# Late weight slabs one unit later in the first feed-forward group, norms copied by ScalarE

**Trace summary.** One profiled execution on the slowest core, in us unless ns is written; L12 is line 12 of the kernel. 1 busy time (PEld: TensorE's weight loads), 2 busy tenths in 40 slices (PEclk: granted clock), 3 DMA queues, 4 the chain that ended last, 5 costly groups with the idle time before them and its releaser, 6 DMA issues.

```text
span 417.7 us, 6242 instructions
## 1 busy us (share of the span) xinstructions
PE 385.2 (92%) x1946; PEld 188.8 (45%) x1946; DVE 229.8 (55%) x501; ACT 186.8 (45%) x298; POOL 149.3 (36%) x178
## 2 busy tenths in 40 slices
PE   3768899999999998989999999999999999999991
PEld 2535545455555543434444444444444444444440
DVE  5778799888885676888325222225222225222234
ACT  4584557678887661875332222222222222222220
POOL 2447179878799874110102600003500003500003
PEclk9989999999999999999999999999999999999996
DMA  7675112433334424260000200000200000100002
GB/s 271 168 269 172 57 50 78 101 78 84 92 103 111 101 69 100 75 151 26 2 1 1 102 0 2 0 0 21 81 0 0 0 0 25 75 2 1 0 2 100
DMA packets 27404, 26.86 MB, mean 64 GB/s; under 512 B 18520, under 2 KB 18544, under 8 KB 27376
## 3 DMA queue, kind: packets, MB, share of 16 engines
q1 hardware_dynamic: 24816, 18.11, 16.3%
q0 software_dynamic: 2560, 8.39, 5.9%
HBM read 18.11 MB, written 4.19 MB: 53 GB/s over the span
## 4 chain that ended last, share of the span: by engine, by line
PE 80%; DVE 10%; issue 4%; POOL 1%; ACT 1%; DMA 1%; DVEq 1%; ACTq 0%; POOLq 0%
PE bank L1293 35%; PE bank L1214 22%; PE bank L1301 17%; PE bank L1146 3%; DVE w_sum L1060 2%; DVE cs L1080 1%; DVE Ml L820 1%; DVE W L1063 1%; PE bank L1168 1%; DMA xs<-in_x,order 1%; DVE row_hot L803 1%; DVE xs L1127 1%; ACT cs L681 1%; DVE X L1124 1%; PE bank L1200 1%
## 5 line engine op out<-in xcount | busy, mean ns | idle before, releaser
L1293 PE MATMUL bank<-X,W 128*128 128x512 f16 (+1 forms) x768 | 173.5, 379 | 2.4 <-DVE late_norms L1069 1.3
L1293 PEld LDWEIGHTS bank<-X,W 128*128 128x128 bf16 x768 | 74.9, 98 | 93.3 <-DVE late_norms L1069 1.8
L1080 DVE SCALAR_TENSOR_TENSOR cs<-bank,up_mul,cs 128x512 f32<-128x512 f32 x48 | 36.0, 749 | 106.8 <-PE bank L1293 106.8
L1301 PE MATMUL bank<-W,cs 128*128 128x512 bf16 x376 | 88.8, 379 | 1.1 <-DVE cs L1088 1.0
L681 ACT ACTIVATE cs<-cs 128x512 f16<-128x512 f32 x47 | 29.6, 629 | 86.3 <-DVE cs L1080 86.3
L674 ACT ACTIVATE cs<-bank,gate_mul 128x512 f32<-128x512 f32 x48 | 32.9, 686 | 78.6 <-PE bank L1293 78.5
L540 POOL TENSOR_TENSOR xs<-xs,X 128x512 f32<-128x512 f32 x12 | 15.3, 1274 | 127.8 <-DVE X L1124 127.5
L1214 PE MATMUL bank<-Mh,X 128*128 x152 | 49.5, 388 | 9.7 <-issue 4.0
L1301 PEld LDWEIGHTS bank<-W,cs 128*128 128x128 f16 x376 | 36.3, 98 | 45.6 <-DVE cs L1088 2.6
L1088 DVE TENSOR_TENSOR cs<-cs 128x512 f16<-128x512 f32 x47 | 32.8, 698 | 34.9 <-ACT cs L681 33.5
L546 POOL DMA_INDIRECT out<-xs,order x16 | 16.7, 1046 | 50.9 <-DVE xs L1127 47.5
(11 more groups left out here) (146 smaller groups left out, 417.5 us busy)
## 6 DMA issues: line engine op xcount, KB each, us to landing
ws<-in_L_ffn_gate_w SPq DMA_DIRECT2D x12, 256.0 KB
ws<-in_L_ffn_up_w SPq DMA_DIRECT2D x12, 256.0 KB
ws<-in_L_ffn_down_w SPq DMA_DIRECT2D x12, 256.0 KB
cs<-in_ctx SPq DMA_DIRECT2D x2, 1024.0 KB, 6.7
X<-in_ctx SPq DMA_DIRECT2D x2, 1024.0 KB
xs<-in_x,order POOLq DMA_INDIRECT x16, 5.2
dsc<-in_L_ffn_down_scale SPq DMA_DIRECT2D x1, 256.0 KB
X<-x2rows SPq DMA_TRANSPOSE x16, 3.1
```

The costliest lines, as they stand in the source:

```text
L1080: v.scalar_tensor_tensor(out=fuse[:, c % 2, :], in0=UP[c % 2][:], scalar=up_mul[:, c:c + 1], in1=sg[:, c % 2, :], op0=ALU.mult, op1=ALU.mu ...
L1293: ins = t_.matmul(dst[c % 2][:].rearrange("p (t i) -> p t i", t=TPG), w, x2_group(g, part, k), start=(k == 0 and part == 0), stop=(k == KC ...
L1301: ins = t_.matmul(ACC[t][:], fuse_part(g, c, part)[:, t * P:(t + 1) * P], W8[:, down_slab(c), :], start=(c == 0 and part == 0), stop=(c == ...
```

**Starting point.**

| | before |
|---|---|
| median of 3 runs | 420.49 us (420.37 to 422.38) |
| profiled execution: time, span | 419.53 us, 417.7 us |
| TensorE (PE) busy | 385.2 us, 92% |
| VectorE (DVE) busy | 229.8 us, 55% |
| ScalarE (ACT) busy | 186.8 us, 45% |
| one unit in the chain of waits, from 200 us on | 3.45 us gate and up (L1293), 1.73 us down (L1301) |

**Computes.**

```python
def _layernorm(x, axis=-1, eps=1e-05):
    m = jnp.mean(x, axis=axis, keepdims=True)
    v = jnp.var(x, axis=axis, keepdims=True)
    return (x - m) / jnp.sqrt(v + eps)

# x: (4, 512, 512); ctx_2048: (4, 512, 512), one square matrix for each of four experts
def _L0_xattn_ref(hidden_states, token_ids, Wg, Wu, Wd):
    ...
    for e in range(E):
        g = jax.nn.silu(jnp.einsum('bsd,fd->bsf', hidden_states, Wg[e]))
        u = jnp.einsum('bsd,fd->bsf', hidden_states, Wu[e])
        y = jnp.einsum('bsf,df->bsd', g * u, Wd[e])
        out = jnp.where((expert_ids == e)[..., None], y, out)
    return out

# gate_w, up_w: (512, 1536); down_w: (1536, 512)
def _L0_ffn_ref(x, gate_w, up_w, down_w, gate_scale, up_scale, down_scale):
    def _quantized_matmul(x, w, scale):
        wq = w.astype(jnp.float8_e4m3fn).astype(x.dtype)
        y = jnp.einsum('bsi,io->bso', x, wq)
        return y * scale
    gate = jax.nn.silu(_quantized_matmul(x, gate_w, gate_scale))
    up = _quantized_matmul(x, up_w, up_scale)
    fuse = gate * up
    return _quantized_matmul(fuse, down_w, down_scale)

x = x + jnp.tanh(g_xattn[0]) * _L0_xattn_ref(_layernorm(x), itok, ctx_2048, ctx_2048, ctx_2048)
x = x + jnp.tanh(g_ffn[0]) * _L0_ffn_ref(_layernorm(x), gate_w, up_w, down_w, gate_scale, up_scale, down_scale)
```

**Change tried.** VectorE's two late slabs ahead of the first fused product go; every pair of late slabs is done one unit later, and the first of a pair's four operations stands between a unit's fused product and its low part. ScalarE takes the absolute values one unit later as well. The copy of the column norms moves from VectorE to ScalarE, between the silu of units 5 to 7 and the absolute values.

```diff
--- before.py
+++ after.py
@@ -696,23 +696,30 @@
                     if 8 <= c < 10:
                         scale_down(2 * KC + 2 * (c - 8) + i)
 
+            def late_norm(c):
+
+                act.wait_ge(norm_done, EARLY_NORMS + 2 * (c - 4))
+                a.activation(late_norms[:, 2 * KC * (c - 4):2 * KC * (c - 3)], GATE[(c + 1) % 2][:, 0:2 * KC],
+                             ACT.Copy).then_inc(norm_read, 1)
+
             last_h_high()
-            late_abs(0)
             gate_silu(0, 0)
             scale_down(0)
             fuse_high(0, 0)
             scale_down(1)
             gate_silu(0, 1)
             fuse_high(0, 1)
-            late_abs(1)
+            late_abs(0)
             scale_down(2)
             scale_down(3)
 
             def group(g, first, last):
                 for c in range(2, IC):
                     gate_silu(g, c)
+                    if first and 5 <= c < 8:
+                        late_norm(c)
                     if first:
-                        late_abs(c)
+                        late_abs(c - 1)
                     fuse_high(g, c)
                     if first:
                         late_second(c)
@@ -1051,23 +1058,21 @@
             aggregate(STEPS + STATS1_LEAD, 1, 1, 2)
             ffn_scales(0, 0, 2)
 
-            def late_slabs(c):
-
-                for n in range(EARLY + 2 * c, min(EARLY + 2 * c + 2, SLABS)):
+            def late_sum(n):
+
+                if n < SLABS:
                     slot = slab_slot(n)
                     dve.wait_ge(abs_done, n + 1)
                     dve.wait_ge(q_done, n)
                     v.scalar_tensor_tensor(out=w_sum[:], in0=w_big[:, slot], scalar=FP8_FLOOR, in1=ws[:, slot],
                                            op0=ALU.max, op1=ALU.add).then_inc(sum_done, 1)
+
+            def late_round(n):
+
+                if n < SLABS:
                     dve.wait_ge(sum_done, n + 1)
-                    v.scalar_tensor_tensor(out=W8[:, n, :], in0=w_big[:, slot], scalar=FP8_FLOOR, in1=w_sum[:],
+                    v.scalar_tensor_tensor(out=W8[:, n, :], in0=w_big[:, slab_slot(n)], scalar=FP8_FLOOR, in1=w_sum[:],
                                            op0=ALU.max, op1=ALU.subtract, reverse1=True).then_inc(q_done, 1)
-
-            def late_norm(c):
-
-                dve.wait_ge(norm_done, EARLY_NORMS + 2 * (c - 4))
-                v.tensor_copy(late_norms[:, 2 * KC * (c - 4):2 * KC * (c - 3)],
-                              GATE[(c + 1) % 2][:, 0:2 * KC]).then_inc(norm_read, 1)
 
             def unit_fuse(g, c):
                 u = g * IC + c
@@ -1088,7 +1093,6 @@
                 v.tensor_tensor(fuse_part(g, c, 1), fuse[:, c % 2, :], fuse_part(g, c, 0),
                                 ALU.subtract).then_inc(fl_done, 1)
 
-            late_slabs(0)
             unit_fuse(0, 0)
             add_expert(STEPS - 1)
             dve.wait_ge(x1_done, STEPS)
@@ -1096,18 +1100,22 @@
             aggregate(STEPS + STATS1_LEAD + 1, 0, 1, 2)
             unit_low(0, 0)
             unit_fuse(0, 1)
-
+            late_sum(EARLY)
             unit_low(0, 1)
-            late_slabs(1)
+            late_round(EARLY)
+            late_sum(EARLY + 1)
+            late_round(EARLY + 1)
 
             def group(g, first, last):
                 for c in range(2, IC):
                     unit_fuse(g, c)
-                    if first and 5 <= c < 8:
-                        late_norm(c)
+                    if first:
+                        late_sum(EARLY + 2 * c - 2)
                     unit_low(g, c)
                     if first:
-                        late_slabs(c)
+                        late_round(EARLY + 2 * c - 2)
+                        late_sum(EARLY + 2 * c - 1)
+                        late_round(EARLY + 2 * c - 1)
                     if first and c == 7:
                         dve.wait_ge(norm_read, 3)
                         ffn_norms(late_norms, 2, 3)
```

**Outcome.** New time over old: 0.9876, so faster.

| | before | after |
|---|---|---|
| median | 420.43 us (419.04 to 422.38, 6 runs) | 415.07 us (414.6 to 417.59, 6 runs) |
| ratio | | 0.9876 (95% interval 0.9847 to 0.9905) |
| profiled execution: time, span | 419.53 us, 417.7 us | 414.61 us, 412.8 us |
| gate and up of unit 1 to gate and up of unit 10, start to start | 209.62 - 157.28 = 52.34 us | 204.69 - 157.26 = 47.43 us |

The kernel after takes 5.4 us less (1.24%), more than the 3.3 us that the prediction named. The last row is the first group as TensorE sees it: 4.91 us less, which is the whole difference of the two spans (417.7 - 412.8 = 4.9 us). The interval of the median's step, 4.0 to 6.4 us, holds both 4.9 and 5.4 us; among later runs of the kernel before with a recorded granted clock of 0.988 or 0.989, five of seven took 419.5 to 419.6 us, and the three runs after at 0.990 took 414.6 us, again 4.9 us apart.

What follows compares the result with a forecast made beforehand. The prediction took TensorE to bound the kernel, at 5.18 us per unit. Its sum was 420.5 - 3.8 (waits won) + 0.4 (late down product), about 417.1 us; it predicted 417.2 us, range 415.9 to 419.0.

Steps and rivals of the forecast that it cites:

- the size of the waits: First group: TensorE stands still 1.3, 1.0, 1.0 and 0.5 us behind VectorE; these 3.8 us are all that can be won.
- the first fused product near 156 us: Start of VectorE's late work: without two slabs ahead, its first fused product runs near 156 instead of 162.84 us.
- the first waits gone: Start of the first group: the earlier first fused product frees the first 1.7 us of TensorE's waiting.
- VectorE's shorter unit: After the first fused product: six operations fill a VectorE unit, some 4.2 us, below TensorE's 5.18, so other waits go.
- what came back: Units 5 to 8: ScalarE's copy stretches VectorE to about 5.3 us; down product of unit 8 starts about 0.4 us late.
- The way to the slower side: Copy's wait stalls TensorE in three units, 1.3 us each; scale chain exposed 3.1 us; about 423.8 us; chance of slower 0.05.

**Why the prediction had the mechanism right and the size wrong.**

**Main cause, as measured.** Two late weight slabs stood ahead of VectorE's first fused product. They waited 3.20 us for the last slab that GpSimd rounds and then took 3.7 us, so that this product started at 162.84 us; without them it started at 156.04 us. VectorE came late from there on, and TensorE waited for VectorE again and again in the first group. With the slabs (and their absolute values) one unit later and nothing else changed, the shift in what follows, the first group took 4.83 us less in the trace; with the whole change 4.91 us, and the median went from 420.43 to 415.07 us. How the 6.8 us divide into the wait for GpSimd and the slabs' own work is read from the trace; no run separated the two.

**The failed step: the size of the waits.** The prediction added the four idle times that the profile gives for TensorE, 1.3 + 1.0 + 1.0 + 0.5 = 3.8 us, and said that this was all that could be won. The true loss was 5.1 us: the kernel before took 52.34 us from the start of unit 1 to that of unit 10, and 47.23 us in a run in which TensorE waited nowhere (the change with the copy back on VectorE). A matmul's row lasts 0.379 us, but the next one starts 0.216 us after it. The idle time ahead of a matmul begins only at the modelled end of the one before, so every wait is shown about 0.16 us too short (six of them: 1.0 us). Another wait of 0.3 us, between the down products of units 0 and 1, lay inside a row that merges 16 matmuls and was seen only in the weight loads. Together that is the missing 1.3 us. With 5.1 in place of 3.8 the prediction's own sum would have been 420.5 - 5.1 + 0.4, about 415.8 us, 0.7 us from the measured median instead of 2. The Trainium skill (Perfetto Trace Analysis, Tensor Engine Instruction (MATMUL, LD_WEIGHTS)) says that the end of a matmul in the profile is computed and not observed; the trace fits that, with starts 0.216 us apart under rows of 0.379 us, but does not itself show when a product ends.

**Right: the first fused product near 156 us, and the first waits gone.** The prediction expected this product near 156 us once no slab stood ahead of it. It started at 156.04 us, and the 2.4 us (shown as 1.7) that TensorE had lost from unit 1 to unit 3 went to zero.

**Right, but not needed: VectorE's shorter unit.** The prediction let VectorE keep pace because a slab operation now fills its wait between fused product and low part, the gap. That part alone, with the slabs left at the front, took 2.74 us off the first group and the kernel to 417.91 us: it clears the later waits and leaves those of the start. The shift alone clears both but for 0.28 us. So the parts are not additive: 4.83 (shift), 2.74 (operation in the gap) and 1.53 us (copy), each alone, make 9.1 us, and together 4.91 us. The later waits, 2.7 us, are counted in the first and again in the second of these, and the copy's 1.53 us are among them. The prediction also left out a part of the quicker pace: two of VectorE's slab operations had taken 0.84 us longer than the rest in the kernel before, and with an operation in the gap they no longer do.

**The longest wait named the copy, and the copy was not the cause.** The 1.3 us wait ahead of unit 6 was put down to the copy of the column norms. With the copy alone moved to ScalarE it went, worth 1.53 us (418.67 us). With everything else changed and the copy put back on VectorE it did not return: 415.1 us, and the first group took 0.2 us less in the trace than with the copy on ScalarE. The copy only stood in VectorE's late queue.

**Right: what came back was small.** The scale chain behind the two last slabs was expected to end 8.5 to 8.8 us after the up product of unit 7 and to hold the down product of unit 8 by 0.4 us. The chain's last operation ended 7.9 us after it (200.12 against 188.74 + 3.45), the fused product of unit 8 that waits for it started 8.5 us after, and the down product was 0.2 us late. The chain itself took 3.0 us, against 3.2 before. The way to the slower side, the copy's wait stalling TensorE in three units and 3.1 us of exposed chain, did not occur; neither did any wait of TensorE in units 5 to 7.

The range was too narrow because it treated the sum of the shown idle times as an upper bound. The median's step of 5.4 us is 0.4 to 0.5 us more than the trace explains, and the interval of that step, 4.0 to 6.4 us, is wider than the difference.

**What to carry to other kernels.**

Measure what TensorE loses from start to start, over a stretch with a known number of matmuls, and compare it with the same stretch where nothing waits; here the idle times of the matmul rows came to 3.8 of 5.1 us, and the weight loads showed a wait that the matmul rows hid. When several waits of the bottleneck lead back to one in-order engine that is late, take the work away ahead of its first delivery before moving the operation that the longest wait names. Parts that each cure the same lateness must not be added up.

**What the runs showed of the hardware.**

VectorE's slab operation took 0.69 us as a rule, but 1.53 to 1.55 us when a GpSimd tensor operation on 128x512 elements had begun 0.15 to 0.24 us before it. With the slabs one unit later and nothing else changed, GpSimd's row

```profile
169.85 1.22 POOL L512 TENSOR_TENSOR x2rows<-x2n,x2rows 128x512 f16<-128x512 f32 x1 [8.60 <-ACT x2n L589]
```

precedes the VectorE operation of 170.08 that took 1.53 us. In the whole change the GpSimd operation begins at 170.34, while VectorE's last slab operation had begun at 169.86, and that one took 0.69 us:

```profile
169.86 0.69 DVE L1074 SCALAR_TENSOR_TENSOR W<-w_big,w_sum 128x512 bf16<-128x512 f32 x1
171.28 0.75 DVE L1085 SCALAR_TENSOR_TENSOR cs<-bank,up_mul,cs 128x512 f32<-128x512 f32 x1 [0.73 <-PE bank L1301]
```

So in the whole change two such collisions of about 0.84 us each disappeared, because GpSimd's operations fell behind the start of VectorE's last one and into its idle time. The kernel before had them at 175.38 and 181.19 us:

```profile
175.15 1.22 POOL L512 TENSOR_TENSOR x2rows<-x2n,x2rows 128x512 f16<-128x512 f32 x1 [8.26 <-ACT x2n L589]
```

```profile
175.38 1.53 DVE L1063 SCALAR_TENSOR_TENSOR W<-w_big,w_sum 128x512 bf16<-128x512 f32 x1
```

It is the operation in the gap that moved them apart, and not the earlier start: with the operation in the gap alone, VectorE as late as before, both were gone (GpSimd at 174.58, VectorE's slab operation already at 174.10 us), and with the slabs one unit later alone both stayed. The Trainium skill (SBUF — State Buffer, SBUF: two separate sides) describes the port pair that VectorE and GpSimd share as locked, against a VectorE operation with two inputs in SBUF, by whichever operation starts first, for the whole of it. The VectorE side of these rows agrees roughly: the extra 0.84 us compares with the 0.99 us that GpSimd's row still had to run. Whether GpSimd waits in its turn cannot be read here, as its row lasts 1.22 us either way.
